# Fewer matmuls on a table of ones between the steps of a two-block transformer kernel

## What was changed

The number of matmuls ahead of the first transposes goes from 3 to 9, and the table for the steps from 110 at 47 places to 13 at ten. The function that issues them, the order of the steps and the plan of the banks stay as they are.

```diff
-AT_START = 3
-EXTRA = {("router1", 0, 0): 1, ("norm_t", 3, 0): 8, ("router2", 0, 0): 5, ("prefix", 2, 0): 2,
-         ("dispatch", 3, 0): 1, ("dispatch", 1, 0): 2, ("experts", 0, 0): 1, ("combine", 0, 0): 3,
-         ("norm_t", 2, 1): 2, ("qkv", 2, 0): 1, ("stack_t", 0, 0): 3, ("norm_t", 1, 1): 2,
-         ("row_max", 0, 1): 2, ("row_max", 0, 4): 2, ("stack_t", 1, 0): 4, ("window", 2, 1): 3,
-         ("norm_t", 0, 2): 1, ("router2", 0, 4): 1, ("prefix", 3, 1): 1, ("logits_sum", 2, 1): 1,
-         ("prefix", 2, 1): 1, ("experts", 0, 1): 3, ("slots", 0, 1): 1, ("combine", 3, 1): 1,
-         ("gate_up", 1, 0): 3, ("down", 0, 0): 4, ("qkv1", 1, 0): 2, ("slots", 2, 1): 2,
-         ("norm_t2", 0, 0): 6, ("norm_t", 3, 3): 3, ("gate_up", 3, 0): 4, ("down", 3, 0): 1,
-         ("split1", 1, 0): 1, ("stack1_t", 1, 0): 4, ("combine", 2, 1): 2, ("resonance", 1, 1): 2,
-         ("resonance", 1, 2): 1, ("split1", 0, 0): 2, ("norm_t", 2, 3): 4, ("resonance", 0, 1): 4,
-         ("resonance", 0, 3): 2, ("resonance", 2, 0): 1, ("project1", 1, 0): 1, ("resonance", 3, 7): 1,
-         ("norm_t", 3, 4): 6, ("gate_up", 1, 1): 1, ("down", 1, 1): 1}
+AT_START = 9
+EXTRA = {("router2", 0, 0): 3, ("logits_sum", 2, 0): 1, ("prefix", 2, 0): 2, ("qkv", 2, 0): 1,
+         ("prefix", 3, 1): 1, ("logits_sum", 2, 1): 1, ("experts", 0, 1): 1, ("slots", 2, 1): 1,
+         ("stack1_t", 1, 0): 1, ("qkv1", 3, 0): 1}
```

## The program it belongs to

```python
x = x + 0.5 * moe(layernorm(x))          # router MLP of 3 layers, top 2 of 8 experts, capacity 40
x = x + window_attention(layernorm(x))   # 16 query heads, 4 key heads of 8 numbers, window 128 either side
x = x + 0.5 * moe(layernorm(x))          # the same weights again
x = x + 0.5 * gated(layernorm(x))        # (silu(x Wg) * (x Wu)) Wd, hidden 384, quantised weights
x = x + resonance_attention(x)           # unit q and k, tanh of the scores in place of softmax, gates
x = x + 0.5 * gated(layernorm(x))        # the same weights again
```

## The kernel as it stood

| | |
|---|---|
| time, median of 3 (lowest to highest) | 337.91 us (337.38 to 338.78) |
| span of the profiled execution, slowest core (all cores) | 336.0 us (332.3 to 336.0) |
| TensorE matmuls busy | 317.9 us, 95% |
| VectorE, ScalarE, GpSimd busy | 218.6, 179.1, 98.2 us |
| mean granted clock, die 0, die 1 | 0.994, 1.000 |
| matmuls on the table of ones | 113 |

### Profiler output for the unedited kernel

How to read it: one execution, slowest core, us unless ns; L and a number is a source line. 1 busy time by engine, 2 the same in 40 slices (tenths; PEclk the granted TensorE clock), 3 DMA queues, 4 the chain that set the end, 5 groups by cost and what they waited for, 6 DMA issues and landing times.

```text
span 336.0 us, 6912 instructions; the slowest of 8 cores (332.3 to 336.0 us)
## 1 busy us (share of the span) xinstructions
PE 317.9 (95%) x2561; PEld 250.2 (74%) x2561; DVE 218.6 (65%) x633; ACT 179.1 (53%) x384; POOL 98.2 (29%) x237
## 2 busy tenths in 40 slices
PE   5899998998899999999999997999999999999995
PEld 4699877997675455455798986998878685765795
DVE  3865687348578778426576669246878776474685
ACT  3545523264756564788735423243254768779621
POOL 4010234005320331446201026001168864640000
PEclk9999999999899999999999999999999999999999
DMA  7992000000000000000000000000000000000010
GB/s 135 328 320 87 3 0 3 2 1 0 2 0 2 0 3 0 2 0 2 2 1 2 2 0 0 2 2 2 0 2 0 3 1 2 0 2 3 2 33 32
DMA packets 2049, 8.25 MB, mean 25 GB/s; under 512 B 224, under 2 KB 992, under 8 KB 1760
## 3 DMA queue, kind: packets, MB, share of 16 engines
q1 hardware_dynamic: 2016, 7.81, 7.8%
HBM read 7.28 MB, written 0.52 MB: 23 GB/s over the span
## 4 chain that ended last, share of the span: by engine, by line
PE 75%; DVE 14%; ACT 3%; DMA 3%; issue 2%; POOL 1%; SPq 0%; DVEq 0%; ACTq 0%
PE psum L558 7%; PE psum L561 6%; PE psum L559 6%; PE psum L671 5%; PE psum L937 5%; PE psum L797 5%; PE psum L929 5%; PE psum L743 4%; PE psum L659 4%; PE psum L781 4%; DVE big_r L1589 3%; PE psum L546 3%; PE psum L912 3%; PE psum L538 3%; DMA kT<-w_router_dram 3%; PE psum L848 3%
## 5 line engine op out<-in xcount | busy, mean ns | idle before, releaser
L1237 POOL TENSOR_TENSOR rstd<-var_eps,minus_half 128x2 f32<-128x2 f32 (+1 forms) x24 | 18.1, 759 | 113.8 <-DVE var_eps L1363 113.5
L1589 DVE TENSOR_REDUCE big_r<-psum 128x4 fp32r<-128x1024 f32 x32 | 38.1, 1223 | 17.0 <-PE psum L750 16.7
L937 PE MATMUL psum<-ones_r 128*128 128x512 f32 x113 | 39.9, 449 | 1.1 <-POOL warm_in L1210 1.1
L558 PE MATMUL psum<-big_r,rW_halves 128*128 128x256 f32 x128 | 37.1, 290 | 0.4 <-DVE rW_halves L1420 0.2
L559 PE MATMUL psum<-big_r,rW_halves 128*128 128x256 f32 x128 | 35.8, 279 | 0.0
L561 PE MATMUL psum<-big_r,rW_halves 128*128 128x256 f32 x128 | 35.7, 279 | 0.0
L1108 ACT ACTIVATE hid<-psum 128x1024 f32<-128x1024 f32 x24 | 24.6, 1028 | 3.2 <-PE psum L781 2.4
L1382 DVE TENSOR_SCALAR xn<-x,mean_var,rstd 128x128 f32<-128x128 f32 x48 | 19.1, 467 | 9.9 <-POOL rstd L1237 9.9
L743 PE MATMUL psum<-kT_r,qT_r 128*128 128x512 f32 x64 | 23.6, 453 | 1.6 <-issue 1.0
L558 PEld LDWEIGHTS psum<-big_r,rW_halves 128*128 128x128 f32 x128 | 24.1, 188 | 1.4 <-issue 1.0
L937 PEld LDWEIGHTS psum<-ones_r 128*128 128x128 f32 x113 | 20.8, 205 | 5.2 <-issue 1.1
(11 more groups left out here) (214 smaller groups left out, 808.1 us busy)
## 6 DMA issues: line engine op xcount, KB each, us to landing
w_expert<-w_expert_dram SPq DMA_DIRECT2D x2, 2048.0 KB, 18.8
kT<-w_router_dram SPq DMA_DIRECT2D x2, 512.0 KB, 9.6
qT<-w_quantised_dram SPq DMA_DIRECT2D x1, 576.0 KB, 21.4
w_dense<-w_dense_dram SPq DMA_DIRECT2D x1, 544.0 KB, 21.7
out_dram<-x SPq DMA_DIRECT2D x4, 128.0 KB, 2.3
x<-x_dram SPq DMA_DIRECT2D x1, 384.0 KB, 6.7
kT<-w_router_dram SPq DMA_DIRECT2D x1, 256.0 KB, 3.0
x<-x_dram SPq DMA_DIRECT2D x1, 128.0 KB, 2.2
```

What stands on the lines that cost most here:

```text
L558: pe.matmul(o, weights[0], high, start=start, stop=False)
L937: pe.matmul(out, ones_r[:, :], ones_r[:, None, :].to_broadcast([P, PSF // P, P]), start=True, stop=True, skip_group_check=True)
L1237: pool.tensor_tensor(rstd[s][:, 0:rows, :], var_eps[s][:, 0:rows, :], minus_half[:, 0:rows, :], ALU.pow) \
L1589: dve.tensor_reduce(qs[s][:, t, 4 * m:4 * m + 4, USED:USED + 1], cols("row_max", s, n, 0, 0, 2 * PSF).rearrange("p (g k) -> p g k", g=KV), ...
```

## A guess before measuring

The prediction took TensorE, busy 95% of the span, as what the change acts on; 337.9 - 7 us off the chain + 10 us for five clock falls gave 341 us, range 331 to 350 us.

## On the chip

Run time stayed within half a per cent, down by 0.44%.

| | before | after |
|---|---|---|
| time, median (lowest to highest) of 21 runs each | 337.45 us (336.02 to 353.95) | 336.31 us (335.17 to 357.21) |
| ratio to before, 95% interval | | 0.9956 (0.9942 to 0.9970) |
| matmuls on the table of ones | 113 | 22 |
| TensorE matmuls busy | 317.9 us | 310.5 us |

The change makes the kernel 0.44% faster, 1.5 us. The highest times of after are of runs in which one or two cores ran at a lower clock, and the ratio leaves them out. In the profiled execution of after, core 2 had the low clock for some 17 us between 265 and 283 us, where no other core had it for more than 7 us. The page is that core's, and so are the 310.5 us of the table; core 7 was busy for 315.3 us in before and 306.1 us in after. What follows reads the other cores, core 7 where one stands for all.

What follows compares the result with a forecast made beforehand.

Steps and rivals of the forecast that it cites:

- Up to 14 us can leave the chain, I expect half of it, 7 us: Table matmuls on TensorE's path, about 16.8 us: some ten stay, about 2 us; half the rest leaves, others becoming waits.
- A share of 5% in the chain of waits: Whole kernel: matmuls on the all-ones table hold 5% of the chain of waits, about 16.8 us of 336.
- Five falls at 2 us, 10 us in all: Second router layer, around 246 us, last norm's transposes, window attention's start: gaps lower the clock, five falls estimated, 10 us.
- the one at the last norm's transposes at 320 us: Last norm's transposes at 320 us, where 6 table matmuls go: named among the places that lose most.
- The price of 2 us: Any fall of the clock: 512-column matmuls take twice as long for some 4 us, so one fall costs about 2 us.
- A gap costs clock: TensorE idled 1.03 us at 88.1 us, then the clock fell to 0.79 and 0.50 for some 4 us.
- The six more at the start: Kernel start: six added matmuls lie in a 2.6 us wait, cost nothing, but their warmth is lost by 12 us.
- The strongest way to the other side: Whole kernel: gaps too short to lower the clock, 10 us of table time returned, 328 us; with two falls, 332 us.

## Afterwards

### Why the prediction was wrong

The prediction was 341 us, slower with a chance of 0.58: 7 us off the chain, 10 us back through five falls of the clock. Measured were 336.3 us against 337.5 us, ratio 0.9956 (0.9942 to 0.9970), slightly faster. The main cause of so small an outcome: the matmuls that went mostly stood in time that TensorE would have waited anyway, about 2 us came off in the middle of the kernel, and the opening gave nearly all of that back, because the second router layer now runs at half rate. The remaining 1.1 us of the 1.5 us is not placed: in the profiled execution the last third came out even, while over the runs with the opening as before all later removals gave 4.0 us, 1.8 us more than the middle's alone.

- **"Up to 14 us can leave the chain, I expect half of it, 7 us" was too high.** Where the clock stayed full the removal was worth 2.2 us in the middle (27 matmuls out there alone: ratio 0.9934, 0.9913 to 0.9955), about 1.1 us in the resonance attention (53.4 to 53.7 us on cores at full clock against 54.6 us), and nothing that could be seen in the stretch of the gated layer: with its table matmuls halved to 256 columns, 34 of them inside the stretch and so 3.6 us less of TensorE's work at full clock, it took 57.8 us against 57.9 us. Sum 3.3 us, not 7. A share of 5% in the chain of waits was read as time that can leave. At the one place where the waits were compared, the wait for VectorE's normalised rows grew from 0.5 to 1.4 us when the eight table matmuls ahead of it gave up 0.9 us: the chain ran through them, and the rows came only 0.5 us behind them.
- **"Five falls at 2 us, 10 us in all" failed more in price than in number.** A core of the changed kernel has two to four recorded falls (the slowed core 2 left out), before none or one. They came near 246 us and at the window attention's start at 88 us, as named, where they reached six cores for three, and at 12 us, ahead of the second router layer, on six cores. One near 264 us was not foreseen, and the one at the last norm's transposes at 320 us did not come. The mis-sized term is the price: by the lengths of the stretches, a core paid about 3.5 us for them in all, an estimate from 1.6 us in the opening, 0.6 us in the middle, 0.5 us near 246 us and 0.8 us near 264 us. The kernel before itself paid 0.6 us on the mean of its cores. So 7 - 10 us became 3.3 less about 2.9 us on the mean core.
- **The price of 2 us was near in the opening.** The changed opening by itself made the kernel 1.8 us slower (ratio 1.0052, 1.0031 to 1.0073). On core 7 of the changed kernel 18 matmuls of the second router layer ran at 0.21 us each in place of 0.12 us, on the path. Two cores without a recorded fall at 12 us ran it at half rate too, with 0.21 us between matmuls from the first router layer on; so the loss is not only that of a fall, but also of a rise that came too late. The later falls were cheaper: 0.5 to 0.9 us at 88 us, from nothing to 1.9 us in the resonance attention, and 0.2 to 0.7 us for one of 7 us near 246 us, where TensorE waits in either case.
- **"A gap costs clock" was read from one core.** TensorE idles the same 1.03 us ahead of the window attention on all eight cores of the kernel before, and the clock fell on three of them and stayed full on five. The gap alone does not decide.
- **A fall can cost less than its length says.** The Trainium skill ("TensorE: Matmul & The Clock Gate", section "Terms") puts the penalty near the throttled time times one less the ratio. At 0.50, an estimate from that page, the 7 us near 246 us would be 3.5 us. The lengths of the stretch show 0.2 to 0.7 us; the measurement decides. In the kernel before, 3.4 us of low clock at 88 us cost 1.6 us, about half, as the page of the Trainium skill has it, while the same fall with the table matmuls gone cost 0.5 to 0.9 us.
- **The six more at the start** lie in the wait of the first transposes, as forecast. On five of eight cores the clock then rose within the first router layer, TensorE idled (3.5 us on core 7), and it was lost again by 13 us. That they cost nothing isn't shown: no run changed them alone.
- **The strongest way to the other side** (clock kept, 10 us returned, 328 us; or two falls, 332 us) had the right side and again far too much returned. With the opening put back and all later removals kept, so without the costliest step, the kernel took 334.75 us, ratio 0.9882 (0.9851 to 0.9912): 4 us faster, the best of all that was run. That is more than 3.3 us, probably in part because the time is that of the slowest core: in the profiled execution of before this was one that lost 1.6 us at 88 us.

What stays open: how much the falls near 246 us cost on their own in the changed kernel, since no run took the matmuls there out altogether with the clock kept; and which of the four places of the opening brings the 1.8 us.

### What to carry to other kernels

A matmul that only keeps the clock up is worth its place where a low clock would hit work on the path: here the opening's set of 17, with eight of them ahead of the second router layer, is worth 1.8 us against the new set of 12, while 27 in the middle cost 2 us where the clock was mostly full with and without them. Judge such matmuls stretch by stretch, by what TensorE would do instead, and not by their sum or by their share in the chain of waits. Making them smaller at the same places tells whether they stand in slack: here at half the columns the clock stayed full.

### What the runs showed of the hardware

- The granted clock can read 1.00 and hide a half rate at the start. On core 7 of the kernel before it is 1.00 from 4 to 10 us, while matmuls of 256 columns start 0.21 us apart; behind 13.8 us they start 0.12 us apart, with the same 1.00. On core 3 of the changed kernel the hidden half rate lasts to 17 us.

```profile
8.00:10.00 2.00, 2.00 (x11) 1.00 0.91 184
...
14.00:16.00 2.00, 2.00 (x20) 1.00 1.03 336
```

- With the 37 table matmuls of the gated layer's stretch at 256 columns the clock stayed full over 234 to 262 us as with 512, with TensorE busy 23.95 of 28 us in place of 26.40.
- The same program loses the clock at different places on different cores of one execution: the kernel before fell at 88 us on three of eight cores, and those took 54.4 to 54.5 us from the first to the last score matmul of the window attention's row maxima, the others 52.8 to 52.9 us.
